# Embedding gathers of four fields by 32 samples, and batch tiles worked in four chunks, in a DLRM kernel with a CIN layer

**Profile.** The page is one execution under the profiler, slowest core; times in us unless marked ns, Lnnn a source line. Parts: engine busy times, 40 slices in busy tenths (PEclk is TensorE's granted clock), DMA queues, the critical chain, the costliest instruction groups (busy, mean ns, idle before and its releaser), DMA issues.

```text
span 174.4 us, 3226 instructions
## 1 busy us (share of the span) xinstructions
PE 161.8 (93%) x1324; PEld 150.0 (86%) x1324; DVE 74.1 (43%) x185; ACT 76.6 (44%) x192; POOL 106.5 (61%) x110
## 2 busy tenths in 40 slices
PE   6699989999789989999998999999899799998995
PEld 6566658998779879989998998999899689998993
DVE  6983652969912406662060295403305870000011
ACT  2067882435454660545546054545613364441021
POOL 4877787778977777777777777777777710000000
PEclk9999999999978999999999999999999999999999
DMA  5991001000001010100001100010011000000000
GB/s 125 347 288 17 11 13 17 13 13 17 4 8 15 15 32 11 15 15 15 11 19 20 24 15 15 11 19 12 15 32 15 11 9 6 0 0 21 0 0 0
DMA packets 6537, 5.44 MB, mean 31 GB/s; under 512 B 3097, under 2 KB 5849, under 8 KB 6394
## 3 DMA queue, kind: packets, MB, share of 16 engines
q1 hardware_dynamic: 3194, 3.52, 6.7%
q0 software_dynamic: 3328, 1.71, 6.5%
HBM read 4.93 MB, written 0.00 MB: 28 GB/s over the span
## 4 chain that ended last, share of the span: by engine, by line
POOL 55%; PE 19%; issue 17%; DVE 3%; DMA 3%; ACT 1%; POOLq 1%
POOL gathered L216 55%; PE bank L243 4%; PE bank L265 3%; PE bank L250 3%; PE bank L233 2%; DMA gathered<-in_tbl,ids_sb 2%; PE bank L295 2%; DVE xy L536 2%; DMA ids_sb<-in_ids 1%; PE bank L271 1%; DVE prodx L527 1%; POOLq L60 1%; PE bank L283 1%; PE bank L279 1%; PE bank L287 1%
## 5 line engine op out<-in xcount | busy, mean ns | idle before, releaser
L216 POOL DMA_INDIRECT gathered<-in_tbl,ids_sb x104 | 105.8, 1017 | 33.0 <-issue 31.4
L243 PE MATMUL bank<-xdiag,prodx 128*127 128x108 f32 x256 | 36.1, 285 | 0.3 <-ACT xdiag L366 0.3
L233 PE MATMUL bank<-ident 128*128 128x128 f32 x242 | 30.6, 289 | 2.1 <-POOL ident L210 1.5
L233 PEld LDWEIGHTS bank<-ident 128*128 128x128 f32 x242 | 29.6, 204 | 3.3 <-POOL ident L210 1.5
L243 PEld LDWEIGHTS bank<-xdiag,prodx 128*127 128x127 f32 x256 | 31.8, 195 | 0.5 <-ACT xdiag L366 0.5
L515 DVE STREAM_TRANSPOSE xp<-gathered 128x288 f32<-128x288 f32 (+2 forms) x16 | 6.5, 408 | 58.9 <-DMA gathered<-in_tbl,ids_sb 58.6
L366 ACT COPY xdiag<-xy 32x288 f32<-32x288 f32 (+2 forms) x64 | 25.0, 391 | 8.7 <-DVE xy L519 8.1
L376 ACT COPY tx<-bank 127x432 f32<-127x432 f32 x32 | 16.6, 518 | 24.4 <-PE bank L243 24.4
L250 PE MATMUL bank<-xdiag,xy 128*99 128x36 f32 x256 | 26.2, 250 | 0.0
L250 PEld LDWEIGHTS bank<-xdiag,xy 128*99 128x99 f32 x256 | 25.5, 169 | 0.0
L265 PE MATMUL bank<-tx,cx 127*128 127x128 f32 x208 | 23.9, 275 | 0.0
(11 more groups left out here) (61 smaller groups left out, 129.0 us busy)
## 6 DMA issues: line engine op xcount, KB each, us to landing
gathered<-in_tbl,ids_sb POOLq DMA_INDIRECT x104, 2.4
tx<-in_L_rec_W SPq DMA_DIRECT2D x1, 1088.0 KB, 7.6
wt<-in_W_top SPq DMA_DIRECT2D x2, 512.0 KB
tx<-in_L_rec_W SPq DMA_DIRECT2D x1, 576.0 KB, 4.0
w1raw<-in_L_rec_W SPq DMA_DIRECT2D x1, 338.0 KB, 3.2
zq<-ty SPq DMA_DIRECT2D x8, 36.0 KB
ids_sb<-in_ids SPq DMA_DIRECT2D x1, 52.0 KB, 2.1
dense_t<-in_dense_ctx SPq DMA_DIRECT2D x1, 32.0 KB, 7.3
```

The lines of the kernel that those rows point to most:

```text
L216: pool.indirect_dma_start(gathered[:, t, f, :], None, tables[f], bass.IndirectOffsetOnAxis(ids_sb[:, t, f:f + 1], axis=0)).then_inc(gather ...
L233: nc.tensor.matmul(bank[b][:, 0:P], ident[:, :], ident[:, :], start=True, stop=True)
L243: mx = nc.tensor.matmul(bank[n % 3][0:XR, i * NX:(i + 1) * NX], px[:, s, :], d[:, s, :], start=True, stop=True)
```

**Timings so far.**

| what | value |
|---|---|
| time, median of 3 runs | 174.75 us (173.99 to 175.81) |
| profiled execution, its own time | 176.22 us |
| profiled execution, span of the trace | 174.4 us |
| TensorE matmuls, busy | 161.8 us (93%) |
| GpSimd, busy | 106.5 us (61%) |
| ScalarE, busy | 76.6 us (44%) |
| VectorE, busy | 74.1 us (43%) |
| indirect gathers (L216) | 104, 1,017 ns each in the mean |
| moments, products (L243), 108 columns | 256 records, 285 ns each in the mean |
| moments, cross pairs (L250), 36 columns | 256 records, 250 ns each in the mean |

**Computes.**

```python
e = jnp.stack([tbl_f[ids[:, f]] for f in range(26)], axis=1)      # 512 x 26 x 32
x1 = einsum('bik,bjk,hij->bhk', e, e, W1) + b1                    # 128 maps
x2 = einsum('bik,bjk,hij->bhk', x1, e, W2) + b2                   # 128 maps
z = concatenate([x1, x2], axis=1).sum(-1)                         # 512 x 256
h = concatenate([z, dense_ctx], axis=1)                           # 512 x 272
h = relu(h @ W_top1 + b_top1)                                     # 512
h = relu(h @ W_top2 + b_top2)                                     # 256
y = h @ W_top3
```

**Patch.** A gather's 128 rows become four fields of 32 samples (8 samples of each group of 32), from one table in which the 26 are laid end to end; the ids are reordered ahead of the launch, and a GpSimd addition makes row numbers of them with the tables' first rows. Per tile there are still 26 gathers: two of fields 8 and 17, which serve two chunks each, and six for each of four chunks of 32 samples. Transposes, products and block-diagonal copies run by chunk, and the moments of a chunk (two units) wait for that chunk alone. The cross-pair matmul streams 96 columns, of which 36 are kept. The warm-up of 54 matmuls ahead of the first tile is gone; the one of 16 between tiles is 10, and stands after the third chunk. The late weight transposes stand around the fourth chunk of the first tile.

```diff
+    DIST, DISTC = NA // 2 + 1, NC // 2
+    RUNS_C = ([(d, 0, d, NC - d) for d in range(DISTC)] + [(d, NC - d, 0, d) for d in range(1, DISTC)] +
+              [(DISTC, 0, DISTC, NC // 2)])
+    WRAP, WRAPC = NA + DIST - 1, NC + 4
+    XPW, XPA, XPC = 2 * WRAP, 2 * WRAP * Q // 4, 4 * WRAP * Q // 4
+    CH, QC = 4, Q // 4
+    SLOTS = F // 2
+    WY = 24
+    NX, NY = G * J, G * WY
-    WARM, WARM_HD, WARM_FIRST, WARM_TILE = 14, 5, 54, 16
+    WARM, WARM_HD, WARM_TILE = 14, 5, 10
...
-            sp.dma_start(ids_sb[:, :, :], ids.rearrange("(t p) f -> p t f", p=P)).then_inc(ids_loaded, 16)
+            sp.dma_start(ids_sb[:, :, :], ids).then_inc(ids_loaded, 16)
+            sp.dma_start(bases_sb[:, :], bases).then_inc(ids_loaded, 16)
...
-            pool.wait_ge(ids_loaded, 16)
+            pool.wait_ge(ids_loaded, 32)
+            nc.gpsimd.tensor_tensor(rows_sb[:, :, :], ids_sb[:, :, :], at(bases_sb, 0, (0, TILES), (1, F)), ALU.add
+                                    ).then_inc(rows_ready, 1)
+            pool.wait_ge(rows_ready, 1)
+
+            def gather(t, slot, arrived):
+                pool.indirect_dma_start(gathered[:, t, slot, :], None, table,
+                                        bass.IndirectOffsetOnAxis(rows_sb[:, t, slot:slot + 1], axis=0)
+                                        ).then_inc(arrived, 16)
+
             for t in range(TILES):
-                for n, (f0, fields, _) in enumerate(PARTS):
-                    for f in range(f0, f0 + fields):
-                        pool.indirect_dma_start(gathered[:, t, f, :], None, tables[f],
-                                                bass.IndirectOffsetOnAxis(ids_sb[:, t, f:f + 1], axis=0)
-                                                ).then_inc(gathered_in[n][t], 16)
+                for b in range(2):
+                    gather(t, b * SLOTS, mixed_in[t][b])
+                    for h in (2 * b, 2 * b + 1):
+                        first = b * SLOTS + 1 + (h % 2) * 6
+                        for i in range(4):
+                            gather(t, first + i, ab_in[t][h])
+                        for i in range(4, 6):
+                            gather(t, first + i, c_in[t][h])
...
                         my = nc.tensor.matmul(bank[YB + n % 2][0:YR, i * NY:(i + 1) * NY], x[:, s, NC:XYW],
-                                              at(d, s * NX + NAB, (J, G), (1, JY)), start=True, stop=True)
+                                              at(d, s * NX + J - WY, (J, G), (1, WY)), start=True, stop=True)
...
@@ -319,23 +343,21 @@
             pe.wait_ge(w1_ready, 3)
             warm_up(WARM_HD)
             weight_transposes(0, EARLY)
-            warm_up(WARM_FIRST)
 
             for t in range(TILES):
-
-                pe.wait_ge(diag_ready, NP * (t + 1))
-                pe.wait_ge(prod_ready, NP * (t + 1))
-                for n in range(4):
-                    moments(t, n * XU // 4, (n + 1) * XU // 4)
-                    if t == 0:
-                        if n == 1:
-                            pe.wait_ge(orders_added, 4)
-                        if n:
-                            weight_transposes(*LATE_PARTS[n - 1])
+                for h in range(CH):
+                    if t == 0 and h == CH - 1:
+                        pe.wait_ge(orders_added, 4)
+                        weight_transposes(LATE[0], LATE[2])
+                    pe.wait_ge(diag_ready, 2 * (CH * t + h) + 2)
+                    pe.wait_ge(prod_ready, CH * t + h + 1)
+                    moments(t, h * XU // CH, (h + 1) * XU // CH)
+                    if t == 0 and h == CH - 1:
+                        weight_transposes(LATE[2], LATE[3])
+                    if h == CH - 2 and t:
+                        warm_up(WARM_TILE, H2[1])
                 cin(t)
                 tower(t)
-                if t + 1 < TILES:
-                    warm_up(WARM_TILE, H2[1])
...
-            def diagonal(t, n):
+            def diagonal(t, h, part):
-                f0, fields, col = PARTS[n]
-                if t < 2 and n == 0:
+                f0, fields, col = ((0, NAB, NC), (NAB, NC, 0))[part]
+                if t < 2 and h == 0 and part == 0:
                     act.wait_ge(consts_ready, t + 1)
-                if t >= 2 and n == 0:
+                if t >= 2 and h == 0 and part == 0:
                     act.wait_ge(y_filled, XU * (t - 1))
-                act.wait_ge(x_transposed, NP * t + n + 1)
+                act.wait_ge(x_transposed, 2 * (CH * t + h) + part + 1)
                 for g in range(G):
-                    last = nc.scalar.copy(d[g * Q:(g + 1) * Q, :, g * J + f0:g * J + f0 + fields],
-                                          x[g * Q:(g + 1) * Q, :, col:col + fields])
+                    last = nc.scalar.copy(d[g * Q:(g + 1) * Q, h * QC:(h + 1) * QC, g * J + f0:g * J + f0 + fields],
+                                          x[g * Q:(g + 1) * Q, h * QC:(h + 1) * QC, col:col + fields])
                 last.then_inc(diag_ready, 1)
 
...
                     nc.scalar.copy(ty[0:YR, :, u * XG * G:(u + 1) * XG * G],
-                                   bank[YB + n % 2][0:YR, 0:XG * NY].rearrange("r (sg j) -> r j sg", j=JY)
+                                   at(bank[YB + n % 2], WY - JY, (1, JY), (WY, XG * G), rows=YR)
                                    ).then_inc(y_out, 1)
...
             empty_prep(0, NAB)
-            diagonal(0, 0)
+            diagonal(0, 0, 0)
+            diagonal(0, 0, 1)
             empty_prep(NAB, U1)
             empty_prep(U1, U1 + EARLY)
-            for n in range(1, NP):
-                diagonal(0, n)
+            diagonal(0, 1, 0)
+            diagonal(0, 1, 1)
             for t in range(TILES):
-                for n in range(4):
-                    sums(t, n * XU // 4, (n + 1) * XU // 4)
-                    if t == 0 and n:
-                        empty_prep(U1 + LATE_PARTS[n - 1][0], U1 + LATE_PARTS[n - 1][1])
+                sums(t, 0, 2)
+                diagonal(t, 2, 0)
+                sums(t, 2, 3)
+                diagonal(t, 2, 1)
+                sums(t, 3, 6)
+                if t == 0:
+                    empty_prep(U1 + LATE[0], U1 + LATE[1])
+                diagonal(t, 3, 0)
+                diagonal(t, 3, 1)
+                if t == 0:
+                    empty_prep(U1 + LATE[1], U1 + LATE[2])
+                sums(t, 6, 8)
+                if t == 0:
+                    empty_prep(U1 + LATE[2], U1 + LATE[3])
                 if t + 1 < TILES:
-                    diagonal(t + 1, 0)
+                    diagonal(t + 1, 0, 0)
+                    diagonal(t + 1, 0, 1)
                 if t == 0:
                     act.wait_ge(tower_loaded, 16 * 7)
                 z_rows(t)
-                if t + 1 < TILES:
-                    diagonal(t + 1, 1)
                 hidden(t)
                 if t + 1 < TILES:
-                    for n in range(2, NP):
-                        diagonal(t + 1, n)
+                    diagonal(t + 1, 1, 0)
+                result(t)
+                if t + 1 < TILES:
+                    diagonal(t + 1, 1, 1)
 
...
-            def transposed(t, n):
-
-                f0, fields, col = PARTS[n]
-                x, w = xy[t % 2], WRAP if n < 2 else NC
-                dve.wait_ge(gathered_in[n][t], 16 * fields)
-                if t >= 2 and n == 0:
+            def mixed(t, b):
+
+                x = xy[t % 2]
+                dve.wait_ge(mixed_in[t][b], 16)
+                if t >= 2 and b == 0:
                     dve.wait_ge(y_filled, XU * (t - 1))
-                    dve.wait_ge(diag_ready, NP * (t - 1))
-                if t or n:
-                    dve.wait_ge(prod_ready, NP * t + n)
-                src = (t * F + f0) * E
-
-            def products(t, n):
+                    dve.wait_ge(diag_ready, 2 * CH * (t - 1))
+                if t or b:
+                    dve.wait_ge(prod_ready, CH * t + 2 * b)
+                src = gathered[:, t, b * SLOTS:b * SLOTS + 1, :]
+                nc.vector.transpose(at(x, 2 * b * QC * XYW + NC + NA - 1, (QC * XYW, 2), (NA, 2), (XYW, QC)), src)
+                nc.vector.transpose(at(xp, NA - 1, (XPA, 2), (WRAP, 2), (XPW, QC)), src)
+
+            def chunk_ab(t, h):
                 x, px = xy[t % 2], prodx[t % 2]
-                f0, fields, col = PARTS[n]
-                dve.wait_ge(x_transposed, NP * t + n + 1)
-                if n < 2:
-                    last = nc.vector.tensor_tensor(at(px, n * TA, (XR, Q), (NA, DIST), (1, NA)),
-                                                   at(x, col, (XYW, Q), (0, DIST), (1, NA)),
-                                                   at(xp, 0, (WRAP, Q), (1, DIST), (1, NA)), ALU.mult)
-                else:
-                    for q in range(col, col + fields):
-                        last = nc.vector.tensor_tensor(at(px, 2 * TA + tri(q), (XR, Q), (1, q + 1)),
-                                                       at(x, 0, (XYW, Q), (1, q + 1)),
```

(195 more changed lines are left out.)

1 line of the change is left out of this document (removed).

**Predicted.** The prediction took the gathers, not TensorE, to bound the kernel. Its sum was 174.75 - 9.5 (last tile's six units) + 1.2 (first gather) + 0.2 (transpose) + 0.3 (wide matmul) = 166.95, predicted as 167.0 us, range 163.5 to 171.5.

**Outcome.** Run time went down by 2.9%.

The changed kernel takes 170.08 us (median, 168.38 to 170.26), the kernel before 174.37 us beside it: a ratio of 0.971 (95% interval 0.963 to 0.979). It is faster by 4.3 us. The profiled execution took 168.38 us, with a span of 166.6 us. Executions of either kernel spread over some 2 to 5 us, the longer ones mostly at a lower clock granted to TensorE. The profiled one was a long one before (176.22 us) and one of the shortest after, so the two traces differ by 7.8 us, more than the medians.

What follows compares the result with a forecast made beforehand.

Steps and rivals of the forecast that it cites:

- the gathers bind the kernel and TensorE waits for the next tile: All tiles: 26 gathers take about 32 us, TensorE's work on a tile at most 30 us, so TensorE waits.
- time that goes into waiting for gathers: Earlier tiles: their moments move ahead too, but only into waiting for gathers; no gain was counted.
- The overlap in the last tile: Last tile: six of eight moment units done while gathers still run, 9.1 to 10.0 us, taken as 9.5 saved.
- 2.2 us from the last transpose to its matmul: Last part's way from transpose to first matmul: 2.0 us before, plus 0.2 us for one small transpose.
- The first gather: Kernel start: the first gather waits for a second small load and an addition, estimated 1.2 us, shifting all gathers.
- The wide stream: Last chunk: the wider cross-pair matmul costs about 0.3 us.
- The clock, expected to be mostly kept: TensorE without the long warm-up: short waits and a clock mostly kept were expected.
- The rival that the prediction named: TensorE's clock falls without long warm-up and with waits before every fourth chunk: about 178 us; slower by over 1%, 0.05.

**Why the prediction was right in direction and too large.**

The kernel was forecast at 167.0 us, 7.75 us faster; it took 170.08, 4.3 us faster. The main cause is that six of the eight units of the first tile's moments now run while that tile is still being gathered, where TensorE had only warmed up before: the first tower ends 9.46 us earlier in the trace. That the forecast came near is in good part luck. Its 9.5 us stood for six units of the last tile; six units of the first tile happened to bring as much.

**The step that failed: that the gathers bind the kernel and TensorE waits for the next tile.** The prediction read this from the chain of waits, 55% of it GpSimd, and from a tile's 26 gathers (about 32 us; 32.4 by the trace) taking longer than TensorE's work on a tile (at most 30 us). That work left out the 16 warm-up matmuls between tiles, 3.7 us. With them the third tile's moments began 31.35 us behind the second's, less than the gathers take, and TensorE's moments waited 0.3 us in all. Nor was it the gathers that this warm-up covered. The last two parts of the next tile stand in VectorE's program behind an instruction of the tower (h2s), and ScalarE's last copy behind them; before the last tile:

```profile
140.36 0.35 DVE L547 TENSOR_SCALAR h2s<-bank,bt 128x128 f32<-128x128 f32 x1 [1.44 <-PE bank L295]
...
140.63 0.38 DVE L515 STREAM_TRANSPOSE xp<-gathered 128x192 f32<-128x192 f32 x1
...
143.22 1.12 ACT L366 COPY xdiag<-xy 32x64 f32<-32x64 f32 x4 [0.20 <-DVE xy L519]
```

The copies ended at 144.34 us, and the moments' weight loads started at 144.65 with no wait. The last gather started at 139.37 us; with the median of 2.4 us to landing its rows were there at about 141.8 (an estimate), 1 us before their transpose at 142.76. In the second tile that slack was 1.6 us (gather started at 74.48, transpose at 78.52). So the pace from tile to tile was set by a round of TensorE, VectorE and ScalarE in program order, with warm-up in its gaps, and not by the gathers. Nor was it needed work of TensorE alone: 30.6 of its 161.8 busy us are warm-up.

The chain came to GpSimd over one short wait near the end; the kernel before, followed back in order of time:

```profile
129.39 3.27 DMA gathered<-in_tbl,ids_sb
...
133.99 1.66 DVE prodx L527
135.64 2.76 DVE xy L536
138.40 0.27 DVE h1s L544
...
138.72 1.40 PE bank L295 x10
```

The third tower waited about 1.3 us for a VectorE instruction that stood behind the products of freshly gathered fields. From there back the chain counts one gather after another, down to the first at 3.12 us, though 1.3 us of waiting were all that stood behind it. The gathers were not far from binding: they take 1.1 us more for a tile than that round did, and by the third tower they had come level.

**Where the gain came from: the first tile.** TensorE used to fill the time until the first tile was gathered with 54 warm-up matmuls (12.2 us). Now six units of moments, 9.5 us at full clock, run there, and the first tower ends at 67.38 us instead of 76.84. With the first tile's moments alone made to wait for all four chunks again (and 70 warm-up matmuls in that wait) the kernel took 180.01 us, 9.85 us more by the medians and 12.2 by the fastest executions. The prediction had written this off as time that goes into waiting for gathers.

**The overlap in the last tile, forecast at 9.5 us, is needed but is another sum.** With the last tile's moments alone waiting for all four chunks, that tile took 6.1 us longer in the trace, and the kernel, at 176.34 us, was 1.4% slower than before (ratio 1.008 to 1.021). So the first tile's gain reaches the end only if the last tile doesn't wait for its last gather with all eight units. Either of the two overlaps, taken away alone, costs more than the whole gain of 4.3 us, so their sums must not be added.

**What the later tiles gave back.** A tile takes 32.4 us, against 31.35 for the second and 32.9 for the third before, and the last stretch 34.4 instead of 33.3. The prediction had 2.2 us from the last transpose to its matmul; it took 5.1 (141.26 to 146.35 us), since ScalarE copies the fourth chunk only behind sums that wait for TensorE's third. With ScalarE's order turned and the warm-up between tiles left out, both together, the tiles stood 30.07 and 30.30 us apart and the kernel took 164.94 us. That 26 gathers take 32.4 us as well was chance: in the kernel whose first tile waits for all four chunks the tiles stood 11 us later and the gathers where they were, and the distance was still 32.4.

**Small terms.** The first gather came 0.67 us later, where 1.2 were forecast, a size for which the prediction named no row. The last came 1.54 us earlier, since the gathers were held up less (103.6 us of busy time, 105.8 before). The wide stream cost nothing, a unit taking 1.59 us with 36 and with 96 columns, where 0.3 us were forecast. A unit has eight records of weight loads with 127 columns and eight with 99, and they took 0.89 and 0.70 us from start to start in both traces, which is the whole 1.59. The Trainium skill says under "TensorE: Matmul & The Clock Gate", section "LDWEIGHTS (loading the stationary operand)", that a weight load's time goes by its columns; the trace agrees (0.89 to 0.70 is as 127 to 99).

**The clock, expected to be mostly kept.** In the profiled execution it was (0.99). The two traces differ by 7.8 us, as much as was forecast, but that is luck too: the one before lay 1.85 us above its median and the one after 1.70 below. A longer execution of the changed kernel, 3.3 us above, lost 1.6 us of it to the lower clock in the first tile, behind a wait for the fourth chunk, and 1.7 us ahead of the first moments. The rival that the prediction named, a clock that falls in the waits, to 178 us, came near when the cross-pair matmul streamed 36 columns: 176.21 us, up to 182.8. That part of the change is worth 6 us by the medians and 3.1 by the fastest executions, which no term of the sum held.

**What to carry to other kernels.**

Ask of the bound first what the busiest engine waits for: the chain gave a side engine 55% over one wait of 1.3 us. Then take filler out of its busy time, as filler hides waits: here it covered what VectorE and ScalarE still had to do for the next tile. Where the round of the busiest engine sets the pace from the first tile on, what counts is how early it starts on work that is needed; filler ahead of the first tile is the place to look. Before cutting a stage into chunks, check the program order of the engines that feed it: a copy for the next chunk that stands behind a result of this one makes a loop of them.

**What the runs showed of the hardware.**

Streaming columns that nobody reads was likely worth time here: with 36 columns in place of 96 the unit at full clock took the same 1.59 us, but the mean granted clock was 0.887 to 0.970 instead of 0.969 to 0.999, with stretches at 0.54 to 0.57 behind waits of 1.05 and 2.20 us, and the time rose by 6 us (3.1 by the fastest executions). The narrow stream alone did not do it: the kernel before had it too, and its executions ran at 0.98 to 1.00.

Some gathers took far longer beside VectorE's additions that combine the weights: two took 3.65 and 3.99 us between 41 and 49 us before, beside 34 such additions, against 0.94 us for most. The Trainium skill says under "SBUF — State Buffer", section "Who interferes with whom", that a VectorE instruction with two SBUF inputs contends with a GpSimd instruction that reads SBUF; both inputs are in SBUF here, and for these two gathers the trace agrees. It does not for all: a product with both inputs in SBUF, 2.85 us long from 69.61 us, ran beside a gather of 0.94 us (70.74). What held the two up is not shown.
